# Paired 16-head attention layers: the maximum as a row of the scores, the sums as a column of the values, the causal mask in pieces; 8-head values in one run

### What does this kernel compute?

```python
def _L1_attn_ref(x, Wc_down, Wq_up, Wkv_up, Wc_proj):
    latent = x @ Wc_down
    q = (latent @ Wq_up).reshape(B, T, 16, 8)
    kv = latent @ Wkv_up
    k, v = kv[..., :8], kv[..., 8:]
    att = jnp.einsum('bthd,bsd->bhts', q, k) / np.sqrt(8)
    att = jax.nn.softmax(jnp.where(causal, att, -jnp.inf), axis=-1)
    y = jnp.einsum('bhts,bsd->bthd', att, v).reshape(B, T, 128)
    return y @ Wc_proj

def _L1_xattn_ref(query, keys, values, mask, Wq, bq, Wk, bk, Wv, bv, Wo, bo):
    q, k, v = (query @ Wq.T + bq), (keys @ Wk.T + bk), (values @ Wv.T + bv)   # 16 heads of 8
    energy = jnp.where(mask == 0, -1e20, jnp.einsum('bhqd,bhkd->bhqk', q, k))
    out = jnp.einsum('bhqk,bhkd->bhqd', jax.nn.softmax(energy / np.sqrt(8)), v)
    return out @ Wo.T + bo

x = x + _L1_attn_ref(_layernorm(x), ...)
x = x + _L1_xattn_ref(_layernorm(x), ctx_1024, ctx_1024, mask, ...)
```

### Which lines change?

In the paired function the queries, the keys and the maxima are moved by DMA into strips of 32 partitions: 8 rows of a head's dimensions, and under them a ninth row that holds the maxima on the query side and -1 on the key side. One group of matmuls with 9 rows then gives the turned scores with the maximum subtracted. The values have 32 columns for each head, with a column of ones behind the 8 of the values, so that one group gives weighted values and sums. Its result has heads on partitions; ScalarE copies it out, TensorE turns it by four transposes, VectorE divides, and TensorE turns the divided heads back, in the step that turns the maxima. The causal mask is added by eight matmuls on quarters of the array (64 x 64) in place of four on the whole of it. GpSimd keeps the spreading of keys alone. The fetch of the next layers' weights is issued in unit 3, where it was issued at the start. In the 8-head layer the values of both halves of a sequence run together, and one copy follows them where there were two.

```diff
+                def place_queries(j):
+                    sp.wait_ge(q_ready, j + 1)
+                    if j >= 2:
+                        sp.wait_ge(shifted, 16 * (j - 1))
+                    for i in range(4):
+                        sp.dma_start(q_rows[rows_of(i, HD), j % 2, :, :], q_t[strip_of(i), j % 2, :]).then_inc(rows_in[j % 2], 16)
...
+                def place_tops(b):
+                    sp.wait_ge(small_ready, b + 1)
+                    sp.dma_start(q_rows[HD:D:QUAD, b // GROUP % 2, :, tokens(b)], small_t[0:D:HD, b % SMALL, 0, :])\
+                        .then_inc(top_in[b % 2], 16)
...
+                for b in range(NBT):
+                    i, u = divmod(b, GROUP)
+                    place_tops(b)
+                    if u == 1 and i + 1 < NGT:
+                        place_queries(i + 1)
+                    if u == 2 and i + 1 < NGT:
+                        place_keys(i + 1)
+                    if b == 3:
+                        at.fetch(sp)
...
+                def add_causal(out, row, mask):
+                    rows = slice(64 * row, 64 * row + 64)
+                    for c in range(2):
+                        nc.tensor.matmul(out[64 * c:64 * c + 64, :, :], ident_b[rows, rows],
+                                         bcast(mask[rows, c, :], [64, 4, T], 1), start=True, stop=False)
...
-                            nc.tensor.matmul(out, ident_b[:, :], bcast(causal_b[:, :], [T, 4, T], 1), start=True, stop=False)
+                            add_causal(out, i % 2, causal_q)
...
-                    for i in range(4):
-                        nc.tensor.matmul(turned_buffer(b, i // 2)[:, i % 2, :, :], k_t[strip_of(i), q, tokens(b)],
-                                         spread_q[strip_of(i), b % 2, :, :], start=not causal, stop=False)
-                    for i in range(4):
-                        nc.tensor.matmul(turned_buffer(b, i // 2)[:, i % 2, :, :], minus[strip_of(i), :],
-                                         spread_top[strip_of(i), b % 2, :, :], start=False, stop=True).then_inc(shifted, 1)
+                            add_causal(turned_buffer(b, i // 2)[:, i % 2, :, :], i % 2, causal_k)
+                        for i in range(4):
+                            nc.tensor.matmul(turned_buffer(b, i // 2)[:, i % 2, :, :], k_rows[rows_of(i, HD + 1), q, 0, tokens(b)],
+                                             q_rows[rows_of(i, HD + 1), q, :, tokens(b)], start=False, stop=True)\
+                                .then_inc(shifted, 1)
+                    else:
+                        for r in range(4):
+                            for i in range(4):
+                                last = nc.tensor.matmul(turned_buffer(b, i // 2)[:, i % 2, r, :],
+                                                        k_rows[rows_of(i, HD + 1), q, r, tokens(b)],
+                                                        q_rows[rows_of(i, HD + 1), q, r, tokens(b)], start=True, stop=True)
...
-                    for r in range(4):
-                        for j in range(4):
-                            last = nc.tensor.matmul(p_pv[QUAD * j:QUAD * (j + 1), 1, :], ones_own[:, r, :],
-                                                    probs_t[:, b % 2, 4 * r + j, :], start=(r == 0), stop=(r == 3))
+                    if b < NB:
+                        for n in range(4):
+                            last = nc.tensor.matmul(p_o[strip_of(n), :, :], v_pad[:, q, u, 0, :],
+                                                    probs_t[:, b % 2, 4 * n:4 * n + 4, :], start=True, stop=True)
+                    else:
+                        for r in range(4):
+                            for n in range(4):
+                                last = nc.tensor.matmul(p_o[strip_of(n), r, :], v_pad[:, q, u, 4 * n + r, :],
+                                                        probs_t[:, b % 2, 4 * n + r, :], start=True, stop=True)
+                    last.then_inc(weighed, 1)
+
+                def turn_out(b):
+                    pe.wait_ge(o_ready, b + 1)
                     for r in range(4):
+                        last = nc.tensor.transpose(p_o[:, r, :], o_t[:, r, :], const["ident"][:, :])
+                    last.then_inc(o_turned, 1)
...
+                def turn_small(s):
+                    out = ring[(min(s, NBT) + 1) % 3]
+                    if s < NBT:
+                        pe.wait_ge(reduced, 2 * s + 2)
+                        last = nc.tensor.transpose(out[:, 0, 0, :], top[:, s % 2, :, :].rearrange("p h d -> p (h d)"),
+                                                   const["ident"][:, :])
...
+                    if s >= LAG:
+                        pe.wait_ge(divided, s - LAG + 1)
+                        last = nc.tensor.transpose(out[:, 0, 1, :], heads[:, :], const["ident"][:, :])
+                    last.then_inc(small_turned, 1)
...
-                    order.then(nc.vector.reciprocal(rec[:, :], p_pv[:, 1, :]))
-                    nc.vector.tensor_tensor(heads_t[:, i % 2, u * T:(u + 1) * T], p_pv[:, 0, :], rec[:, :], ALU.mult)\
-                        .then_inc(divided, 1)
+                    order.then(nc.vector.reciprocal(rec[:, :, :], out[:, :, :, HD]))
+                    nc.vector.tensor_tensor(heads[:, :].rearrange("q (n r d) -> q r n d", r=4, d=HD), out[:, :, :, 0:HD],
+                                            bcast(rec[:, :, :], [T, 4, 4, HD], 3), ALU.mult).then_inc(divided, 1)
...
@@ attention8
-                def values(g):
-                    s, half = divmod(g, 2)
+                def values(s):
...
-                    for b in range(2):
-                        for part in range(2):
-                            for odd in range(2):
+                    for half in range(2):
+                        for b in range(2):
+                            for part in range(2):
+                                for odd in range(2):
```

More of the change, by code:

```diff
@@ L490, in attention16_turned_pair @@
     NBT, NGT = 2 * NB, 2 * NG
+    SMALL, LAG = 8, 3
     with ExitStack() as ctx:
@@ L526, in attention16_turned_pair @@
         setup = L.sem("setup")
+        causal_ready = L.sem("causal_ready")
+        masks_ready = L.sem("masks_ready")
         ctx_in = L.sem("ctx_in")
@@ L539, in attention16_turned_pair @@
         spread_k_ready = L.sem("spread_k_ready")
-        spread_q_ready = L.sem("spread_q_ready")
+        rows_in = [L.sem(f"rows_in{n}") for n in range(2)]
+        top_in = [L.sem(f"top_in{n}") for n in range(2)]
         scored = L.sem("scored")
         reduced = L.sem("reduced")
-        top_turned = L.sem("top_turned")
-        top_t_ready = L.sem("top_t_ready")
-        spread_top_ready = L.sem("spread_top_ready")
+        small_turned = L.sem("small_turned")
+        small_ready = L.sem("small_ready")
         shifted = L.sem("shifted")
@@ L548, in attention16_turned_pair @@
         weighed = L.sem("weighed")
+        o_ready = L.sem("o_ready")
+        o_turned = L.sem("o_turned")
         divided = L.sem("divided")
@@ L567, in _ @@
             def _(sp):
[L568 to L571, removed]
-                    sp.dma_start(c_t[:, :], ctx_t[:, j * GROUP * T:(j + 1) * GROUP * T]).then_inc(ctx_in, 16)
+                def place_queries(j):
[4 more added lines that the diff above has]
+                        sp.dma_start(q_rows[rows_of(i, HD), j % 2, :, :], q_t[strip_of(i), j % 2, :]).then_inc(rows_in[j % 2], 16)
@@ new lines, in place_keys @@
+                def place_keys(j):
+                    sp.wait_ge(k_ready, j + 1)
+                    if j == 0:
+                        sp.wait_ge(setup, 1)
+                    if j >= 2:
+                        sp.wait_ge(shifted, 16 * (j - 1))
+                    for i in range(4):
+                        if second(j):
+                            sp.dma_start(k_rows[rows_of(i, HD), j % 2, :, :], k_t[strip_of(i), j % 2, :])\
+                                .then_inc(rows_in[j % 2], 16)
+                        else:
+                            sp.dma_start(k_rows[rows_of(i, HD), j % 2, 0, :], k_t[QUAD * i:QUAD * (i + 1):4, j % 2, :])\
+                                .then_inc(rows_in[j % 2], 16)
@@ new lines, in _ @@
+                place_queries(0)
+                place_keys(0)
+                for b in range(NBT):
[7 more added lines that the diff above has]
+                        at.fetch(sp)
+                    if u == 3 and NG + 1 <= i + 2 < NGT:
+                        load_context(i + 2 - NG)
@@ L641, in scores @@
                                          spread_k[strip_of(i), b % 2, :, :], start=False, stop=True).then_inc(scored, 1)
[L643 to L646, removed]
+                def turn_small(s):
[5 more added lines that the diff above has]
+                    else:
+                        pe.wait_ge(expd, 2 * NBT - 3)
+                        pe.wait_ge(small_ready, s)
+                    if s >= LAG:
+                        pe.wait_ge(divided, s - LAG + 1)
```

(114 more changed lines are left out.)

131 lines of the change are left out of this document (57 added, 74 removed).

### What does the profiler show before the change?

One profiled execution on the slowest core, in us unless ns is written; L12 is line 12 of the kernel. 1 busy time (PEld: TensorE's weight loads), 2 busy tenths in 40 slices (PEclk: granted clock), 3 DMA queues, 4 the chain that ended last, 5 costly groups with the idle time before them and its releaser, 6 DMA issues. The chain is left out here.

```text
span 2982.9 us, 54285 instructions
## 1 busy us (share of the span) xinstructions
PE 2509.1 (84%) x21230; PEld 1472.3 (49%) x21258; DVE 1933.6 (65%) x3935; ACT 1485.9 (50%) x3086; POOL 590.8 (20%) x565
## 2 busy tenths in 40 slices
PE   6888879999779979999996999969997998466565
PEld 3555546666534434445553444436564564244443
DVE  7988845555577655556765545458886224888884
ACT  5676647777522222223333444439882332556564
POOL 2343411111100023344441000002112204010100
PEclk9998889999889989999997999969997999588887
DMA  2000010000000010000000000020002112000000
GB/s 64 2 2 2 2 39 8 5 8 5 28 10 1 1 44 2 2 2 13 9 9 20 1 1 1 1 93 13 9 5 67 41 38 58 1 11 29 15 29 11
DMA packets 42079, 52.10 MB, mean 17 GB/s; under 512 B 9179, under 2 KB 30948, under 8 KB 40804
## 3 DMA queue, kind: packets, MB, share of 16 engines
q1 hardware_dynamic: 39780, 44.44, 4.6%
q0 software_dynamic: 2048, 4.20, 0.5%
HBM read 39.44 MB, written 9.18 MB: 16 GB/s over the span
## 5 line engine op out<-in xcount | busy, mean ns | idle before, releaser
L130 POOL TENSOR_TENSOR l_rstd<-l_moments,const_minus_half 128x4 f32<-128x4 f32 x88 | 106.2, 1207 | 991.5 <-DVE l_moments L124 986.5
L810 DVE TENSOR_REDUCE l_top<-l_ring 128x8 f32<-128x1024 f32 x128 | 150.9, 1221 | 78.1 <-PE l_ring L640 78.0
L3249 DVE SCALAR_TENSOR_TENSOR l_mix<-l_decay,l_cb 128x1024 f32<-128x1024 f32 x128 | 172.4, 1359 | 36.9 <-ACT l_decay L3127 35.9
L3127 ACT ACTIVATE l_decay<-l_p_ring 128x1024 f32<-128x1024 f32 x128 | 129.9, 1022 | 98.0 <-PE l_p_ring L3001 96.7
L350 ACT ACTIVATE l_probs<-l_probs,l_minus_top 128x128 f32<-128x128 f32 x512 | 156.9, 395 | 33.7 <-DVE l_minus_top L410 33.6
L2280 DVE TENSOR_TENSOR l_hidden<-l_act_out,l_p_spread 128x512 f32<-128x512 f32 x128 | 85.9, 685 | 103.7 <-ACT l_act_out L2116 102.8
L755 ACT ACTIVATE l_probs_t<-l_ring 128x1024 f32<-128x1024 f32 x64 | 62.1, 1022 | 171.0 <-PE l_ring L665 171.0
L1212 DVE TENSOR_REDUCE l_minus_top<-l_p_score 128x4 f32<-128x1024 f32 x64 | 78.3, 1224 | 106.3 <-PE l_p_score L1040 102.5
L1942 PE MATMUL l_p_out<-l_hidden,w_wd 128*128 128x512 f32 x256 | 134.3, 607 | 13.8 <-DVE l_hidden L2280 12.5
L2116 ACT ACTIVATE l_act_out<-l_p_gate,w_eb 128x512 f32<-128x512 f32 x128 | 86.4, 686 | 105.5 <-PE l_p_gate L1924 105.0
L1924 PE MATMUL l_p_gate<-l_h_t,w_wg 128*128 128x512 f32 x256 | 136.9, 618 | 0.2 <-issue 0.2
(11 more groups left out here) (544 smaller groups left out, 6440.3 us busy)
## 6 DMA issues: line engine op xcount, KB each, us to landing
l_c_t<-in_ctx_t SPq DMA_DIRECT2D x24, 256.0 KB, 2.7
l_rows_in<-l_zero SPq DMA_DIRECT2D x1, 2432.0 KB
l_tile_h<-l_rows_in SPq DMA_DIRECT2D x38, 64.0 KB, 1.9
l_rows_out<-l_tile_y SPq DMA_DIRECT2D x38, 64.0 KB, 1.5
w_mask<-in_mask SPq DMA_DIRECT2D x1, 2048.0 KB, 9.4
w_wg<-in_l2f_wg SPq DMA_DIRECT2D x1, 2048.0 KB
w_wu<-in_l2f_wu SPq DMA_DIRECT2D x1, 2048.0 KB
w_wd<-in_l2f_wd SPq DMA_DIRECT2D x1, 2048.0 KB
```

Source lines behind the costliest of these rows:

```text
L130: return nc.gpsimd.tensor_tensor(rstd[:, :], moments[:, :, 1], minus_half[:, 0:moments.shape[1]], ALU.pow)
L810: nc.vector.tensor_reduce(top[:, b % 2, half * HALF:(half + 1) * HALF, 0], s, AX.X, ALU.max)\
L3127: nc.scalar.activation(decay[:, g % RING, :, :], p_ring[slot % 2][:, :, :], ACT.Exp).then_inc(evicted, 1)
L3249: nc.vector.scalar_tensor_tensor(mix[:, g % RING, :, :], decay[:, g % RING, :, :], 1.0, bcast(cb[:, i % 2, n // 4, :], [T, QH, T], 1), ALU ...
```

### How long did it take before?

| what | value |
| --- | --- |
| median of three runs | 2984.23 us (2978.72 to 2988.85) |
| profiled execution, its own time | 2984.71 us |
| its span in the profile | 2982.9 us |
| TensorE matmul (PE) busy | 2509.1 us, 84% |
| VectorE (DVE) busy | 1933.6 us, 65% |
| ScalarE (ACT) busy | 1485.9 us, 50% |
| GpSimd (POOL) busy | 590.8 us, 20% |
| first and last maximum of the paired function start | 1086.2 and 1575.7 us |
| first and last maximum of the 8-head layer start | 421.2 and 790.6 us |

### Did it help?

Run time went down by 1.3%.

| what | before | after |
| --- | --- | --- |
| median | 2984.05 us (four runs) | 2943.33 us (2942.29 to 2954.78, four runs) |
| ratio | 1 | 0.9873, interval 0.9843 to 0.9902 |
| profiled execution, its own time | 2984.71 us | 2954.78 us |
| 8-head layer, first to last maximum | 369.4 us (421.2 to 790.6) | 356.9 us (425.0 to 781.9) |
| paired function, first to last maximum | 489.5 us (1086.2 to 1575.7) | 469.3 us (1077.6 to 1546.9) |

The kernel is faster by 41 us, where 102 us had been forecast. In the profiled executions 12.5 us come from the 8-head layer and 20.2 from the paired function; before the first and behind the last of these maxima the traces differ by +3.8 and -1.1 us.

What follows compares the result with a forecast made beforehand. The prediction took the paired function to be bound by TensorE, busy 95%. Its terms: 2984 - 170 (matmuls gone) + 52 (transposes) + 8 (fetch) + 10 (waits) = 2884 us; it predicted 2882 us, range 2848 to 2925.

Steps and rivals of the forecast that it cites:

- The step that failed: Paired function: matmuls are busy 469.86 of 494.00 us, so what leaves TensorE's queue there should leave the time.
- new waits: Paired function: with a shorter queue TensorE waits oftener for the maximum of the same unit, 10 us added.
- the fetch of weights: Paired function: five slices of 2.5 us now stand in front of one unit's maxima, about 8 us added, once.
- the granted clock of 1.00: Paired function: the clock at which TensorE's matmuls were busy 469.86 of 494.00 us; no change of it was counted.
- The rival: Paired function, from the experiments: the clock falls because the new matmuls keep less of the array at work; no chance given.
- The sums: Paired function: this group of TensorE's matmuls goes whole, 69.2 us off.
- the subtraction of the maxima: Paired function: this group of TensorE's matmuls goes whole, 67.0 us off.
- The mask in quarters: Paired function, causal mask: four matmuls run side by side on quarters, halving 34.5 and 32.8 us, about 34 us off.
- Four transposes a unit: Paired function: four transposes added on TensorE in each unit, 64 groups of four, about 42 us added.
- The transpose of the divided heads: Paired function: one more transpose a unit on TensorE, beside that of the maxima, about 10 us added.
- The round trip of the maxima by DMA: Paired function: each transfer lands in about 1.9 us, mostly hidden behind scores and values of the next unit.
- The 8-head layer: That layer keeps its matmuls and loses a copy on VectorE: counted as zero, a few us either way.

### Why was the prediction wrong?

**The main cause.** The kernel became faster by 41 us and not by the forecast 102, because the change also moved VectorE's other work (adding the output to x, statistics, normalising, copying values) behind the copy of the turned maxima and the division, for both of which VectorE has to wait for TensorE. At the start of a group of four units (the transpose of normalised rows) and at its end (the output projection) TensorE writes into one and the same PSUM buffer, which VectorE must have read out before: by adding the output to x, and by copying the values. TensorE now waits for both. In the trace VectorE stood idle for 71.2 us ahead of its copy of the turned maxima, with its other work behind it; with the old order it was 21.7 us. With VectorE's order alone put back, the changed kernel took 2883.3 us, ratio to before 0.9661 (0.9645 to 0.9677); as changed it takes 2943.3 us, ratio 0.9873. That is 60 us. The opposite test agrees: this order alone, in the kernel before, made that kernel 103 us slower (3087.3 us).

**The step that failed.** The prediction went through TensorE's matmuls and held that what leaves its queue leaves the time, since TensorE was busy for 95% of the paired function and VectorE for only 304 of 494 us. It put 10 us on new waits, and looked for them at the maximum of the same unit alone. It never asked what the new place of VectorE's other work would hold up. A busy share of 62% says that VectorE has time, not that it delivers in time: TensorE waited 21.3 us for the addition to x and 15.1 us for the copying of values, neither of which had cost it anything before. In the terms of its sum, new idle time of TensorE was put at 18 us (10 of waits and 8 behind the fetch of weights) and was 41 in the profiled execution (24.1 to 65.2), and TensorE's matmuls were to be busy for 118 us less and were for 62 (465.9 to 403.8).

**The clock was taken as given.** The prediction reckoned at the granted clock of 1.00 that the paired function had. In the changed kernel it was 0.87, with stretches at the lower level, 1.2 GHz, behind waits of 1.9 and 2.1 us; 32 value matmuls of one shape took 1.94 us in such a stretch and 1.08 us outside. Nearly all of these waits stand in the cross-attention. In the causal half, where the waits were 0.86 and 1.36 us, the clock stood at 1.00 from 1150 to 1275 us, and lower ahead of that and behind it; what made it fall there was not found. With the order put back the clock was 0.96, and the same matmuls were busy for 364.5 us in place of 403.8. So of the 69 us that the order cost in the paired function of the two profiled executions, 39 are matmuls run slower and 30 idle time; by the medians the order cost 60 us, as the profiled execution of the changed kernel was 11 us above its median. The Trainium skill, page "TensorE: Matmul & The Clock Gate", section "A second HAM failure mode: psum-queue depth-cycling", tells of a kernel whose TensorE idles briefly and often between groups of matmuls and whose clock goes to and fro between its two levels for it. This trace agrees: 0.54 in the 6 us behind a wait of 2.09 us, 1.00 in the 7 us after that.

**The rival has a part.** The new form of the matmuls was the other explanation of the clock. With the turned scores on 32 rows in place of 9, zero below the ninth on the query side, the clock rose to 0.95 and the time fell to 2931.4 us, 12 us less, while the two waits stayed at 21.3 and 15.1 us. (Beside the rows, only the zeroing ahead of the first unit was added.) The trace of the changed kernel overstates the rise from 0.87: over the whole kernel it had a clock of 0.891, its other three executions 0.896 to 0.898, and the four with 32 rows 0.903. With the order put back as well, 32 rows took 2880.4 us against 2883.3, intervals overlapping. So the rows in use counted where TensorE also waited, and brought nothing that could be told without these waits. Why the clock takes it so is not settled by these runs, nor why it stays at 0.96 and not 1.00 with the order put back; the other new forms (the mask in quarters, no group for the sums) were not tried apart.

**The terms of the sum, where the order does not hide them.** In the run with the order put back TensorE's busy time fell by 101 us (465.9 to 364.5; forecast 118) and the paired function by 90 us (489.5 to 399.7); its idle time rose by 11 us (24.1 to 35.5; forecast 18).

- The sums (69.2 us) and the subtraction of the maxima (67.0 us) left TensorE whole, as forecast.
- The mask in quarters was to be halved, 34 us less. It went from 67.3 to 42.3 us (21.8 and 20.5), 25 us less: eight matmuls on quarters take less than four on the whole array, but not half.
- Four transposes a unit: 42 us forecast, 39.4 measured. The transpose of the divided heads: 10 forecast, 18 measured. The prediction divided the 9.8 us of busy time of 60 transposes in the kernel before by 60, but those run four in a row and overlap; the mean of one in the same row is 286 ns, which gives 18.
- The round trip of the maxima by DMA was to be hidden but for 8 us behind the fetch of weights; TensorE waited for it once, 4.4 us as changed and 5.4 us with the order put back.

**The 8-head layer was counted as zero.** Changed alone, it made the kernel before 12.0 us faster (2971.8 us, ratio 0.9956, 0.9939 to 0.9973). Its matmuls are the same in number. One thing that the trace shows to go is a wait ahead of the value matmuls' weight loads, 25.0 us in 32 times, 0.78 us each: one run of values a sequence, in place of two, is one change fewer from matmuls on the whole array to matmuls on two halves of its columns. The Trainium skill, page "TensorEngine Tiling (Array Packing)", section "Tiling Modes", says that changing the tiling mode drains TensorE; the 0.78 us at each change agree with that. But 25.0 us of such waits went and the time fell by 12.0, and the same edit drops 32 copies on VectorE and moves a share of the projections: how much of the 12 us is the drain was not tried by itself.

That the predicted 2882 us and the 2883.3 us of the run with the order put back lie so close is partly chance: the sum wanted 100 us from the paired function and nothing from the 8-head layer, and there the paired function gave 90 and the 8-head layer 12. Within the 90, matmuls 17 us dearer than forecast were partly made up by 7 us less idle time.

### What carries over to other kernels?

An engine that is busy for little over half of a stretch can still set its pace, by the order in which it delivers: when a diff moves work in an engine's program, list who waits for the moved piece and how far ahead of its use it now ends, and do it for the small pieces of work at the seams of a loop too. Look also for a buffer that two engines hand to and fro: the waits here were for one PSUM buffer to be read out, and whether a second buffer would have taken them away was not tried. On TensorE a wait can cost twice, as idle time and as a lower clock behind it (30 and 39 us in the two traces). Joining two runs of matmuls of one shape into one is worth a try: with 32 such joins, and a copy less at each, one layer became 12.0 us faster.

### What did the runs show of the hardware that I had not expected?

- TensorE's clock left 1.00 after waits of only 1.9 and 2.1 us. Through waits of 0.86 and 1.36 us in the causal half it stayed at 1.00 for 125 us (1150 to 1275 us). With the old matmuls and longer waits (up to 3.2 us) the paired function had 0.94, with the new ones 0.87.
- Of two kernels with the same waits and the same columns, the one whose turned scores used 32 rows of a strip had the clock at 0.95, the one with 9 rows at 0.87, though the added rows were zero on one side. Over the whole kernel, in the executions that agree with the median, it was 0.903 against 0.896 to 0.898.
- The two runs of value matmuls of the 8-head layer, joined into one with one copy fewer behind them, saved 0.38 us a sequence (12.0 us over 32), with no matmul less on TensorE.
